# Moving the inverse transform's results back one row a DMA, with the last two units on the SyncE and ScalarE queues

## The chip, the cores and the metric

The kernel runs on all 8 cores of one Trainium2 chip, with no communication between them: each core handles 4 of the 32 images. The metric is the device time in microseconds of the slowest core.

## The reference

Input x is (32, 64, 56, 56) float32. Two blocks are computed.

```
x = x + (batch_norm(conv3x3(sign(LN_c(x)), binary weights)) + LN_c(x))   # layer norm over channels first
t = tokens of x (image, 3136, 64)
t = t + STU(LN(t))          # one of four branches, picked by argmax; sequence cut to T, T/2, T/4 or T/8
STU(u) = sum over 16 filters k:  causal FFT convolution of u with filter k, times a 64x64 matrix (plus and minus parts)
         + three delayed copies of u, each times a 64x64 matrix
```

The FFT length is 4096. The kernel computes the second block in the frequency domain: a transform of the tokens, one 64x64 complex matrix per frequency, and the transform back.

## The kernel before

`convolve_and_prepare` runs the layer norm, the convolution, the first step of the token transform and the preparation of the per-frequency matrices. It takes roughly the first 120 us. `mix_frequencies`, where the change lies, does the rest.

The frequencies are cut into 64 slots (two rows each, real and imaginary: 128 rows), 4 slots to a unit, so 16 units (NUNIT) of two tiles (UNIT_TILES) of four rows. The token index is split in 32 residues a (NA) and 98 blocks b.

Each unit u goes through these stages. The PE order is the list made by `frequency_chunks`; unit u's transform, unit u-1's mixing and unit u-2's transform back are interleaved in it.

- SyncE (SP) loads the transform matrix `fwd` (128 KB, L982) and the unit's signals `z_in` (two DMAs of 128 KB, L991); now and then it stores 16 rows of signals (512 KB, L996) to DRAM for later units.
- TensorE transforms them into `x_bank` (L1053); ScalarE copies them to `xs`.
- TensorE builds the unit's frequency matrices in 16 chunks of a ring of five PSUM banks (L1059); ScalarE and VectorE save them to `hf`.
- TensorE mixes: 256 small matmuls (L1079). VectorE saves the result to `y_sb` (L1172; it lies in the tile `xn`, so the profile calls it xn).
- `move_y` on SP (L1007) moves `y_sb` to `yt`, four DMAs of 128 KB, one for each image, each from 32 partitions to all 128.
- TensorE transforms back (`back`, L1091) after waiting for `y_moved` and `inv_loaded`; VectorE copies the bank to `wf` (L1189). `wf` is 128 partitions (row r of 4, residue a of 32) by two tiles by 256 floats.
- GpSimd (POOL) moves each tile of `wf` to four rows of `w_in` (L1041): 128 partitions of 1 KB are gathered into 4 partitions of 32 KB. That is one DMA a tile, two a unit, 32 in all, counted on `w_moved`. Before it copies into `wf` again, VectorE waits for the move of two units earlier.
- When all 128 rows of `w_in` are there, `last_step` (L1108) makes 16 outputs of 8 matmuls each; every one contracts over all 128 rows. VectorE adds each to x (L1185), and SP stores x in two DMAs (L1030).

At the end, with unit 15: its mixing is saved, SP moves its y, TensorE runs `back` for unit 14 and then for unit 15, VectorE copies each to `wf`, POOL moves four tiles, and only then can `last_step` begin. ScalarE has nothing left in this stretch.

SP works through its list in order: at step u a store (u even, to u = 10), the load of unit u+2, the y move of unit u-1, the `inv` load of unit u.

Of the kernel before, what the change touches and what calls it, by code (L numbers as in the profile page):

```python
# [28 lines left out]
NIMG = ALL_IMG // NCORES  # L29
# [8 lines left out]
NA = 32  # L38
# [5 lines left out]
TILE_SLOTS = 2  # L44
NTILE = NSLOT // TILE_SLOTS
UNIT_SLOTS = 4
UNIT_TILES = UNIT_SLOTS // TILE_SLOTS
NUNIT = NSLOT // UNIT_SLOTS
# [817 lines left out]
PARTS = 4  # L866
# [7 lines left out]
NIMG_ORDER = (0, 2, 1, 3)  # L874
# [37 lines left out]
def mix_frequencies(nc, d, keep):  # L912
# [5 lines left out]
    with ExitStack() as own:  # L918
        def sb(name, shape, dt=F32):
            return own.enter_context(nc.sbuf_tensor(name, shape, dt))  # L920

        def sem(name):
            return own.enter_context(nc.semaphore(name))
# [3 lines left out]
        inv = [sb(f"inv{i}", [128, UNIT_SLOTS, 64]) for i in range(2)]  # L927
# [11 lines left out]
        x, m_sta, v_mov, w_in = keep["x"], keep["m_sta"], keep["v_mov"], keep["w_in"]  # L939
# [4 lines left out]
        y_sb = [t.rearrange("p (g r s e) -> p g r s e", g=NG, r=2, e=CH) for t in moves[0:2]]  # L944
        yt = [t.rearrange("p (i s e) -> p i s e", i=NIMG, e=CH) for t in moves[2:4]]
        wf = [sb(f"wf{i}", [128, UNIT_TILES, NIMG * CH]) for i in range(2)]
# [3 lines left out]
        y_moved = [sem(f"y_moved{i}") for i in range(2)]  # L950
        w_moved = [sem(f"w_moved{i}") for i in range(2)]
# [3 lines left out]
        packed_done = sem("packed_done")  # L955
        saved = {e: sem("saved_by_" + e) for e in ("act", "dve")}
        out_pairs = d["out"].rearrange("(q i) c h w -> q (i c) (h w)", i=2)
        block = own.enter_context(nc.Block())

        def wait_saved(eng, *chunk):  # L960
            e, n = place[chunk]
            eng.wait_ge(saved[e], n)
# [10 lines left out]
        def wait_ready(eng, *chunk):  # L973
            eng.wait_ge(chunk_ready, at[chunk] + 1)

        def wait_mixed(eng, u, g):
            eng.wait_ge(mix_ready, NG * u + g + 1)

        @block.sync
        def _(sp):  # L980
            def load(u):
                sp.dma_start(fwd[u % 2][:].rearrange("p t n -> p (t n)"), d["c_both"][u]  # L982
                             ).then_inc(z_loaded[u % 2], 16)
                n = u // Z_UNITS
                if n:
                    sp.wait_ge(z_stored[n % 2], 16 * ((n + 1) // 2))
                else:
                    sp.wait_ge(keep["first_stored"], 16 * NTOK)
                for t in range(UNIT_TILES):
                    row = 2 * (UNIT_SLOTS * u + TILE_SLOTS * t)  # L990
                    sp.dma_start(z_in[u % 2][:, t, :], d["signals"][row:row + 2 * TILE_SLOTS].rearrange("p a n -> (p a) n")  # L991
                                 ).then_inc(z_loaded[u % 2], 16)

            def store_signals(n):
                rows = slice(Z_ROWS * n, Z_ROWS * n + Z_ROWS)
                sp.dma_start(d["signals"][rows].rearrange("p a n -> p (a n)"),  # L996
                             w_in[rows].rearrange("p a n -> p (a n)")).then_inc(z_stored[n % 2], 16)

            def load_inv(u):
                sp.dma_start(inv[u % 2][:].rearrange("p s n -> p (s n)"), d["c_inv"][u]).then_inc(inv_loaded[u % 2], 16)  # L1000

            def move_y(u):
                wait_saved(sp, "mix", u, PARTS - 1)
                if u >= 2:
                    wait_ready(sp, "inv", u - 2, 0)
                for i in range(NIMG):
                    sp.dma_start(yt[u % 2][:, i].rearrange("p s e -> p (s e)"),  # L1007
                                 y_sb[u % 2][NIMG_ORDER[i]:128:NIMG].rearrange("p g r s e -> p (g r s e)")
                                 ).then_inc(y_moved[u % 2], 16)

            for u in range(2):
                load(u)
            store_signals(1)
            for u in range(2):
                load_inv(u)
            for u in range(NUNIT):
                if u % Z_UNITS == 0 and u // Z_UNITS + 2 < NUNIT // Z_UNITS:
                    store_signals(u // Z_UNITS + 2)
                if u + 2 < NUNIT:
                    sp.wait_ge(x_ready, u + 1)  # L1020
                    load(u + 2)
                if u >= 1:
                    move_y(u - 1)
                if u >= 2:
                    wait_ready(sp, "inv", u - 2, 0)
                    load_inv(u)
            move_y(NUNIT - 1)
            for q in range(NPAIR):
                wait_saved(sp, "out", q, NTOK - 1)
                sp.dma_start(out_pairs[q], x[q][:]).then_inc(out_stored, 16)  # L1030
            sp.wait_ge(out_stored, 16 * NPAIR)

        @block.gpsimd
        def _(pool):
            for t in (xs_all[0], packed, xs_all[1]):
                nc.gpsimd.memset(t[:], 0.0).then_inc(zero_columns, 1)
            for u in range(NUNIT):
                wait_saved(pool, "inv", u, 0)
                for t in range(UNIT_TILES):
                    row = 2 * (UNIT_SLOTS * u + TILE_SLOTS * t)  # L1040
                    pool.dma_start(w_in[row:row + 2 * TILE_SLOTS].rearrange("p a n -> p (a n)"), wf[u % 2][:, t]  # L1041
                                   ).then_inc(w_moved[u % 2], 16)

        @block.tensor
        def _(pe):
# [56 lines left out]
            def last_step(q, c, bank):  # L1102
                if (q, c) == (0, 0):
                    for s in range(2):
                        pe.wait_ge(w_moved[s], 16 * UNIT_TILES * (NUNIT // 2))
                for j in range(ACH):
                    a = ACH * c + j
                    mm = nc.tensor.matmul(bank[:, NB * j:NB * j + NB], w_in[:, a, 128 * q:128 * q + 128],  # L1108
                                          keep["last"][:, a // MASKG, 0:NB], start=True, stop=True)
                mm.then_inc(chunk_ready, 1)  # L1110

            for (stage, u, k), _ in chunks:
# [8 lines left out]
                n = at[stage, u, k]  # L1121
# [37 lines left out]
        def saver(eng, name, copy):  # L1159
            for chunk in order[name]:  # L1160
                stage, u, k = chunk
                if stage == "xs":
                    save_signals(eng, name, copy, u, k)
                    if (u, k) == (0, X_COPIES // 2 - 1):
                        pack_signals(eng, copy, lambda dst, src: nc.scalar.activation(dst, src, ACT.Copy, scale=-1.0))
                    continue
                if stage == "mix":
                    g = k // 2
                    wait_mixed(eng, u, g)
                    if u >= 2:  # L1170
                        eng.wait_ge(y_moved[u % 2], 16 * NIMG * (u // 2))
                    copy(y_sb[u % 2][:, g], mixed[:, g, :].rearrange("p (s r e) -> p r s e", r=2, e=CH)  # L1172
                         ).then_inc(saved[name], 1)
                    continue
                wait_ready(eng, *chunk)
                bank = ring[:, at[chunk] % RING, :]
                if stage == "h":
                    if u >= 2:
                        wait_mixed(eng, u - 2, NG - 1)
                    copy(hf[u % 2][:, :, :, 4 * k:4 * k + 4], bank.rearrange("p (e r f) -> p f r e", r=2, f=UF)  # L1180
                         ).then_inc(saved[name], 1)
                elif stage in ("xt", "out"):
                    v = x[u][:].rearrange("p (b a) -> p b a", a=NA)[:, :, ACH * k:ACH * k + ACH]
                    y = bank[:, 0:ACH * NB].rearrange("p (a b) -> p b a", a=ACH)
                    nc.vector.tensor_tensor(v, y, v, ALU.add).then_inc(saved[name], 1)  # L1185
                else:
                    if u >= 2:
                        eng.wait_ge(w_moved[u % 2], 16 * UNIT_TILES * (u // 2))
                    copy(wf[u % 2].rearrange("p t n -> p (t n)"), bank).then_inc(saved[name], 1)  # L1189

        @block.scalar
        def _(act):
            saver(act, "act", lambda dst, src: nc.scalar.activation(dst, src, ACT.Copy))  # L1193

        @block.vector
        def _(dve):
            saver(dve, "dve", nc.vector.tensor_copy)
# [59 lines left out]
```

## Time and profile before

| | |
|---|---|
| three runs, us | 358.6, 363.75, 369.94; median 363.75 |
| profiled execution, us | 359.17 |
| span of its slowest core (core 0), us | 357.4 |
| spans of the other cores, us | 342.5 to 355.3 |
| PE busy | 284.4 us, 80% |
| DVE busy | 211.0 us, 59% |
| ACT busy | 180.6 us, 51% |
| POOL busy | 76.5 us, 21% |
| hardware DMA queue | 26018 packets, 35.84 MB, 47.0% of 16 engines |
| software DMA queue (GpSimd's) | 4608 packets, 4.25 MB, 9.9% |
| first to last w_in move, start | 147.57 to 326.89 us |
| first matmul of last_step | 334.41 us |

The profiled execution's own time is 1.77 us more than its span. It is one of the two quicker of the executions shown. The engines' shares are averages over stages: what counts for the change is the stretch from 147 us on, in which `w_in` is moved, and the 25 us before `last_step`.

### The profile page before, as it was taken

To read this page: it belongs to the slowest core of one execution; us is meant where nothing else is said; L and a number is where in the kernel's file an instruction comes from. 1 tells how busy PE (TensorE), PEld (TensorE's weight loads), DVE (VectorE), ACT (ScalarE), POOL (GpSimd) and SP (SyncE) were. 2 spreads that over 40 slices of the span, in tenths; PEclk is the share of its full clock that TensorE was granted. 3 is DMA by queue.
4 is the path that set the end of the run, shared out by engine and by line. 5 is a ranking of instruction groups with operands and counts; after the bars stand their busy time and mean duration, and the time that the engine had idled before them with its cause. 6 is when DMAs were issued, how large, how long until landed. Compare 5 with 4: busy or idle time off the path is not lost.

```text
span 357.4 us, 9511 instructions; the slowest of 8 cores (342.5 to 357.4 us)
## 1 busy us (share of the span) xinstructions
PE 284.4 (80%) x4043; PEld 220.6 (62%) x4043; DVE 211.0 (59%) x338; ACT 180.6 (51%) x291; POOL 76.5 (21%) x73
## 2 busy tenths in 40 slices
PE   0969859979989889979669979679798989560592
PEld 0555359836933778868557768567587878440592
DVE  1867796997590766657437557537565667340162
ACT  0789981648264777646527546526564657000000
POOL 4400550994632400110101111011011101120000
PEclk9999997998996999999989999989999999986599
DMA  7995800040002978494928796939867753643034
GB/s 167 295 324 202 216 0 2 14 90 4 0 0 42 165 146 152 113 210 56 118 60 160 148 186 74 117 86 182 118 109 144 105 91 73 117 68 35 5 155 206
DMA packets 30668, 40.69 MB, mean 114 GB/s; under 512 B 7184, under 2 KB 27634, under 8 KB 30130
## 3 DMA queue, kind: packets, MB, share of 16 engines
q1 hardware_dynamic: 26018, 35.84, 47.0%
q0 software_dynamic: 4608, 4.25, 9.9%
q8 instruction: 32, 0.52, 0.7%
q14 instruction: 10, 0.08, 0.1%
HBM read 18.06 MB, written 8.45 MB: 74 GB/s over the span
## 4 chain that ended last, share of the span: by engine, by line
PE 52%; issue 9%; DMA 2%; DVE 2%; ACT 1%; POOL 0%; POOLq 0%
PE mixed L1079 18%; PE ring L1059 18%; PE x_bank L1053 5%; PE ring L1091 5%; PE ring L1108 5%; DMA w_in<-wf 2%; PE ring L1098 2%; DVE xn L1172 1%; ACT hf L1193 0%; ACT packed L1193 0%; DVE xs L1144 0%; DVE wf L1189 0%; POOL w_in L1041 0%; ACT xs L1193 0%; DVE x L1185 0%
## 5 line engine op out<-in xcount | busy, mean ns | idle before, releaser
L1193 ACT ACTIVATE hf<-ring 128x512 f32<-128x512 f32 x131 | 71.8, 596 | 75.3 <-PE ring L1059 75.0
L1180 DVE COPY hf<-ring 128x512 f32<-128x512 f32 x125 | 81.0, 685 | 48.4 <-PE ring L1059 48.4
L1059 PE MATMUL ring<-v_mov,m_sta 128*128 128x128 f16 x1024 | 71.2, 222 | 9.0 <-issue 7.6
L1079 PE MATMUL mixed<-hf,xs 128*32 128x128 f32 x2046 | 70.8, 277 | 7.2 <-issue 7.2
L1059 PEld LDWEIGHTS ring<-v_mov,m_sta 128*128 128x128 f16 x1024 | 60.7, 99 | 19.8 <-issue 13.9
L1079 PEld LDWEIGHTS mixed<-hf,xs 128*32 128x32 f32 x2046 | 53.1, 110 | 15.0 <-issue 9.0
L1041 POOL DMA_DIRECT2D w_in<-wf x32 | 22.3, 702 | 184.1 <-DVE wf L1189 178.7
L1193 ACT ACTIVATE xs<-x_bank 64x256 f32<-64x256 f32 x62 | 37.8, 609 | 1.8 <-PE x_bank L1053 0.7
L1185 DVE TENSOR_TENSOR x<-ring,x 128x392 f32<-128x392 f32 x32 | 17.5, 563 | 31.5 <-PE ring L1108 20.8
L1172 DVE COPY xn<-mixed 128x512 f32<-128x512 f32 x32 | 22.1, 692 | 13.6 <-PE mixed L1079 13.6
L426 PE MATMUL ring_b<-signs_padded,conv_w 128*128 128x448 bf16 x126 | 26.5, 371 | 3.5 <-DVE x L800 3.5
L1091 PE MATMUL ring<-xn,inv 128*64 128x256 f32 x128 | 18.4, 406 | 12.8 <-issue 9.0
L1108 PE MATMUL ring<-last_masked,w_in 128*128 128x98 f32 x128 | 16.5, 297 | 13.7 <-DMA w_in<-wf 13.7
L436 PE MATMUL ring_b<-ident_center,x 128*98 128x128 f32 x128 | 23.4, 352 | 4.7 <-DVE x L800 4.7
L436 PEld LDWEIGHTS ring_b<-ident_center,x 128*98 128x98 f32 x128 | 23.0, 267 | 5.3 <-DVE x L800 5.3
L1108 PEld LDWEIGHTS ring<-last_masked,w_in 128*128 128x128 f32 x128 | 16.4, 213 | 13.8 <-issue 13.8
L585 POOL TENSOR_TENSOR xn<-xn,stat 98x1024 f32<-98x1024 f32 x8 | 17.2, 2178 | 27.4 <-DVE stat L189 27.4
L426 PEld LDWEIGHTS ring_b<-signs_padded,conv_w 128*128 128x128 bf16 x126 | 12.5, 101 | 17.1 <-DVE x L800 4.7
L1189 DVE COPY wf<-ring 128x512 f32<-128x512 f32 x16 | 11.1, 692 | 19.0 <-PE ring L1091 19.0
L411 PE MATMUL ring_a<-x,ident_center 128*128 128x448 f32 x28 | 13.8, 649 | 9.0 <-DMA x<-in_x 9.0
L1091 PEld LDWEIGHTS ring<-xn,inv 128*64 128x64 f32 x128 | 8.6, 141 | 18.3 <-issue 10.3
L1053 PEld LDWEIGHTS x_bank<-fwd,z_in 128*128 128x128 f32 x128 | 16.0, 196 | 5.8 <-issue 5.2
(115 smaller groups left out, 294.9 us busy)
## 6 DMA issues: line engine op xcount, KB each, us to landing
xn<-xn SPq DMA_DIRECT2D x64, 128.0 KB, 2.7
z_in<-signals_scratch SPq DMA_DIRECT2D x32, 128.0 KB, 6.9
w_in<-wf POOLq DMA_DIRECT2D x32, 128.0 KB, 8.4
signals_scratch<-w_in SPq DMA_DIRECT2D x7, 512.0 KB, 7.9
out_dram<-x SPq DMA_DIRECT2D x2, 1568.0 KB, 5.9
w_in<-in_c_fwd SPq DMA_DIRECT2D x4, 512.0 KB, 14.3
fwd<-in_c_both SPq DMA_DIRECT2D x16, 128.0 KB, 6.9
inv<-in_c_inv SPq DMA_DIRECT2D x16, 128.0 KB, 8.0
```

Source lines behind the costliest of these rows:

```text
L426: mm = nc.tensor.matmul(bank[:, 0:CW], conv_w[:, t, :], pad[q][:, row:row + CROWS, t % 3:t % 3 + WID], start=(t == 0), stop=(t == 8))
L436: mm = nc.tensor.matmul(bank[0:NB, 128 * j:128 * j + 128], x[q][:, ACH * c + j:TOK:NA], center_of, start=True, stop=True)
L1041: pool.dma_start(w_in[row:row + 2 * TILE_SLOTS].rearrange("p a n -> p (a n)"), wf[u % 2][:, t]).then_inc(w_moved[u % 2], 16)
L1053: mm = nc.tensor.matmul(out[:, q, :, t, :], z_in[u % 2][:, t, 128 * q:128 * q + 128], fwd[u % 2][:, t, :], start=True, stop=True)
L1059: mm = nc.tensor.matmul(bank[:, 128 * i:128 * i + 128], m_sta[:, 4 * k + i, :], v_mov[:, 2 * UF * u:2 * UF * u + 2 * UF], start=True, stop ...
L1079: mm = nc.tensor.matmul(out[32 * j:32 * j + 32, s], sta, hf[u % 2][:, f], start=(h == 0), stop=(h == HALVES - 1), tile_position=(0, 32 * j))
L1091: mm = nc.tensor.matmul(bank[64 * sl:64 * sl + 64, 256 * t:256 * t + 256], inv[u % 2][:, s, :], yt[u % 2][:, :, s, :], start=True, stop=Tr ...
L1108: mm = nc.tensor.matmul(bank[:, NB * j:NB * j + NB], w_in[:, a, 128 * q:128 * q + 128], keep["last"][:, a // MASKG, 0:NB], start=True, sto ...
L1172: copy(y_sb[u % 2][:, g], mixed[:, g, :].rearrange("p (s r e) -> p r s e", r=2, e=CH)).then_inc(saved[name], 1)
L1180: copy(hf[u % 2][:, :, :, 4 * k:4 * k + 4], bank.rearrange("p (e r f) -> p f r e", r=2, f=UF)).then_inc(saved[name], 1)
L1185: nc.vector.tensor_tensor(v, y, v, ALU.add).then_inc(saved[name], 1)
L1193: saver(act, "act", lambda dst, src: nc.scalar.activation(dst, src, ACT.Copy))
```

## The change

A new helper `move_w_rows` moves one tile row by row: four DMAs of 32 KB, each from 32 partitions of `wf` (1 KB in each) to one partition of `w_in`. GpSimd issues eight of these a unit for units 0 to 13. For units 14 and 15 tile 0 goes on SP's queue and tile 1 on ScalarE's, on semaphores of their own (`tail_moved`). `move_y` becomes a helper too; for unit 15 SP moves images 0 and 1, ScalarE 2 and 3. The bytes moved are the same.

```diff
+        tail_moved = [sem(f"tail_moved{i}") for i in range(2)]
...
+        def move_y(eng, u, images):
+            wait_saved(eng, "mix", u, PARTS - 1)
+            if u >= 2:
+                wait_ready(eng, "inv", u - 2, 0)
+            for i in images:
+                eng.dma_start(yt[u % 2][:, i].rearrange("p s e -> p (s e)"),
+                              y_sb[u % 2][NIMG_ORDER[i]:128:NIMG].rearrange("p g r s e -> p (g r s e)")
+                              ).then_inc(y_moved[u % 2], 16)
+
+        def move_w_rows(eng, u, t, moved):
+
+            wait_saved(eng, "inv", u, 0)
+            for r in range(2 * TILE_SLOTS):
+                row = 2 * (UNIT_SLOTS * u + TILE_SLOTS * t) + r
+                eng.dma_start(w_in[row:row + 1], wf[u % 2][NA * r:NA * r + NA, t]).then_inc(moved[u % 2], 16)
...
                 if u >= 1:
-                    move_y(u - 1)
+                    move_y(sp, u - 1, range(NIMG))
...
-            move_y(NUNIT - 1)
+            move_y(sp, NUNIT - 1, (0, 1))
+            for u in (NUNIT - 2, NUNIT - 1):
+                move_w_rows(sp, u, 0, tail_moved)
             for q in range(NPAIR):
                 wait_saved(sp, "out", q, NTOK - 1)
...
-            for u in range(NUNIT):
-                wait_saved(pool, "inv", u, 0)
+            for u in range(NUNIT - 2):
                 for t in range(UNIT_TILES):
-                    row = 2 * (UNIT_SLOTS * u + TILE_SLOTS * t)
-                    pool.dma_start(w_in[row:row + 2 * TILE_SLOTS].rearrange("p a n -> p (a n)"), wf[u % 2][:, t]
-                                   ).then_inc(w_moved[u % 2], 16)
+                    move_w_rows(pool, u, t, w_moved)
...
                     for s in range(2):
-                        pe.wait_ge(w_moved[s], 16 * UNIT_TILES * (NUNIT // 2))
+                        pe.wait_ge(w_moved[s], 16 * 2 * UNIT_SLOTS * (NUNIT // 2 - 1))
+                        pe.wait_ge(tail_moved[s], 16 * 2 * UNIT_SLOTS)
...
                     if u >= 2:
-                        eng.wait_ge(w_moved[u % 2], 16 * UNIT_TILES * (u // 2))
+                        eng.wait_ge(w_moved[u % 2], 16 * 2 * UNIT_SLOTS * (u // 2))
...
         def _(act):
             saver(act, "act", lambda dst, src: nc.scalar.activation(dst, src, ACT.Copy))
+            move_y(act, NUNIT - 1, (2, 3))
+            for u in (NUNIT - 2, NUNIT - 1):
+                move_w_rows(act, u, 1, tail_moved)
```

## Rows read from the trace of the kernel before

**Rows 1.** Timeline, core 0, the end: start, length, engine, line, operation, count [idle before]
```profile
309.62 2.46 SPq L1007 DMA_DIRECT2D xn<-xn  x4
314.74 1.97 PE L1091 MATMUL ring<-xn,inv 128*64 128x256 f32 x8 [5.07 <-issue]
316.76 0.69 DVE L1189 COPY wf<-ring 128x512 f32<-128x512 f32 x1 [6.22 <-PE ring L1091]
317.75 1.37 POOL L1041 DMA_DIRECT2D w_in<-wf  x2 [11.59 <-DVE wf L1189]
319.96 0.69 DVE L1189 COPY wf<-ring 128x512 f32<-128x512 f32 x1 [0.20 <-PE ring L1091]
320.95 0.69 POOL L1041 DMA_DIRECT2D w_in<-wf  x1 [1.83 <-DVE wf L1189]
326.89 0.70 POOL L1041 DMA_DIRECT2D w_in<-wf  x1 [5.25 <-issue]
334.41 16.50 PE L1108 MATMUL ring<-last_masked,w_in 128*128 128x98 f32 x128 [13.67 <-DMA w_in<-wf]
```

**Rows 2.** DMA view, 328 to 333 us: the last tile's move alone, 40 slices
```profile
GB/s 0 2 39 37 0 66 0 0 0 0 0 66 66 98 131 66 66 0 66 33 33 0 33 66 0 33 0 33 33 33 33 0 33 0 0 0 0 0 0 0
DMA packets 144, 0.13 MB, mean 27 GB/s; under 512 B 112, under 2 KB 112, under 8 KB 144
q0 software_dynamic: 144, 0.13, 21.8%
```

**Rows 3.** DMA view, 294 to 296 us: no w_in packets in flight
```profile
q1 hardware_dynamic: 432, 0.39, 59.1%
```

**Rows 4.** DMA view, 212 to 213 us: a store of signals begins
```profile
DMA packets 129, 0.61 MB, mean 607 GB/s; under 512 B 16, under 2 KB 113, under 8 KB 113
q1 hardware_dynamic: 128, 0.59, 543.6%
```

**Rows 5.** Timeline, GpSimd: moves of units 0 and 13
```profile
147.57 1.73 POOL L1041 DMA_DIRECT2D w_in<-wf  x2 [26.42 <-DVE wf L1189]
...
304.78 1.37 POOL L1041 DMA_DIRECT2D w_in<-wf  x2 [8.68 <-DVE wf L1189]
```

**Rows 6.** Windows, one unit and thirteen: us, busy by engine, clock, DMA share, GB/s
```profile
211.30:221.30 10.00, 10.00 (x211) 8.25 (x209) 7.14 (x11) 6.66 (x12) 1.33 (x2) 1.00 0.98 120
147.60:304.80 157.20, 135.19 (x2704) 110.41 (x2702) 93.14 (x143) 87.08 (x156) 18.18 (x27) 0.98 0.75 120
```

**Rows 7.** DMA view, 205 to 207 us: w_in move beside other traffic
```profile
q1 hardware_dynamic: 193, 0.17, 93.9%
q0 software_dynamic: 32, 0.04, 16.2%
```

**Rows 8.** DMA view, issues starting 294.7 to 295.3, then 306 to 307: median us to landing
```profile
xn<-xn SPq DMA_DIRECT2D x1, 128.0 KB, 2.1
inv<-in_c_inv SPq DMA_DIRECT2D x1, 128.0 KB, 2.6
...
inv<-in_c_inv SPq DMA_DIRECT2D x1, 128.0 KB, 9.5
```

**Rows 9.** Timeline, TensorE: stalls inside a unit
```profile
173.03 0.68 PE L1059 MATMUL ring<-v_mov,m_sta 128*128 128x128 f16 x9 [3.09 <-issue]
...
258.22 0.51 PE L1059 MATMUL ring<-v_mov,m_sta 128*128 128x128 f16 x6 [2.30 <-issue]
```

**Rows 10.** Timeline, SyncE: stores of signals, and loads right behind one
```profile
159.45 0.45 SPq L996 DMA_DIRECT2D signals_scratch<-w_in  x1
...
212.12 6.66 SPq L991 DMA_DIRECT2D z_in<-signals_scratch  x2
...
240.56 1.02 SPq L996 DMA_DIRECT2D signals_scratch<-w_in  x1
```

**Rows 11.** Source view of L1041: forms (ns min/median/max) and landing
```profile
L1041 POOL DMA_DIRECT2D w_in<-wf x32: 688/691/1015, 147.6 to 326.9; - x32
DMA to landing us min/median/max: 4.3/8.4/15.2
```

More of the change, by code:

```diff
@@ L1000, in load_inv @@
                 sp.dma_start(inv[u % 2][:].rearrange("p s n -> p (s n)"), d["c_inv"][u]).then_inc(inv_loaded[u % 2], 16)
[L1002 to L1009, printed above, removed]
             for u in range(2):
```

## The prediction

> **What bounds the kernel now.** I read three things in this order: the end of the timeline, the DMA view of one move on its own, and the steady stretch window by window.
>
> The end first. Unit 15's y move is issued at 309.62 us, TensorE transforms unit 14 back at 314.74 us, and VectorE saves units 14 and 15 at 316.76 and 319.96 us. GpSimd issues unit 14's two tiles at 317.75 us, unit 15's first at 320.95 us and its second only at 326.89 us, after 5.25 us in which it waits for nothing that the profile names. `last_step` starts at 334.41 us, 13.67 us late, released by that last move [rows 1]. So from 320.65 us (319.96 + 0.69) to 334.41 us the w_in moves alone set the time. Of these 13.8 us the unexplained gap is 5.25, and the last tile's own way 7.4 to 7.5 (326.89 to 334.41).
>
> What does one move cost in itself? The last tile has the DMA engines to itself. Its packets fill 36 of 40 slices of 0.125 us, 4.5 us for 0.13 MB: 29 GB/s. They hold 21.8% of 16 engines for 5 us, that is 17.4 engine-us, so 3.9 engines were busy at once [rows 2]. Four engines, four destination rows, and all four together only 29 GB/s, 7 each. Is 7 GB/s what an engine can do? No: in a stretch without these moves 432 packets (0.39 MB) cost 59.1% of 16 engines for 2 us, 18.9 engine-us, or 44 ns for about 1 KB: over 20 GB/s an engine [rows 3]. The second case of few rows is the store of signals, which reads 16 rows of `w_in`: 128 packets cost 543.6% of 16 engines for 1 us, 87 engine-us, of which 113 small ones take 5. The other 15 take 5.4 us each for 32 KB, 6 GB/s an engine [rows 4]. Both fit a limit that four neighbouring rows share, of 24 to 29 GB/s, whichever engines serve them.
>
> The Trainium skill's SBUF — State Buffer (section Door 1: The DMA port swizzle) has the same limit: partitions 0 to 3 lie behind one port of about 27 GB/s, and so on in fours. The rows here agree, with 29 and 24 GB/s. The Trainium skill speaks against this change there: by it a tile's four rows share one port however they are issued.
>
> Third, the steady stretch. From unit 0's w_in move to unit 13's, 147.57 to 304.78 us, there are 13 units in 157.2 us, 12.1 each [rows 5]. A unit on which nothing comes late takes 10.0 us, all of it TensorE's, and the DMA engines are marked busy 98% of it [rows 6]. That is not 98% of their capacity: beside a w_in move 193 hardware packets (0.17 MB) hold the engines 93.9% of 2 us, 156 ns each instead of 44 [rows 3, 7]. A transfer that takes 2.1 to 2.6 us otherwise needs 9.5 us then [rows 8]. An engine that stands before a crowded row holds up what is queued behind it. TensorE also stalls five times inside a unit, 2.2 to 3.1 us each, 13.5 us in all, released by nothing shown [rows 9].
>
> **Part 1: the rows of units 0 to 13 on GpSimd.** The bytes and destination stay; a row's 32 KB now comes from 32 partitions into one. The trace has no such DMA, so I bound it. If a row is spread over all engines, its time is a quarter of the tile's: 4.5 / 4 = 1.12 us, and a unit's eight rows take 9.0 us. In the old form the two tiles of a unit could run beside each other, on different rows and different engines. Now they follow each other in one queue, and every engine has a share of every row, so all 16 stand before the same four rows at a time. Bounds: 4.5 us a unit if the two tiles still overlapped (nothing lost), 9.0 if not. I take 9.0, since rows of one queue are served in order.
>
> The rest of the traffic of a unit: y 512 KB, inv 128, fwd 128, z_in 256, together 1 MB or 64 packets an engine, at 44 ns [rows 3] 2.8 us. Over 13 units that is 37 us, less 2 for the two last without loads. Stores of signals: four of the seven fall into the stretch, 159.45 to 240.56 us [rows 10], at 5.4 us of all engines [rows 4]: 22 us. The sum is 13 x 9.0 + 35 + 22 = 174 us of DMA in a stretch that now lasts 157.2: **+17**. Were the stores wholly hidden, 152 us, it would be nothing; were the 13.5 us of TensorE stalls to come on top, since all engines and not a half of them are held, +30. I take +16. By the 27 GB/s of the Trainium skill's SBUF — State Buffer, an estimate, a row would take 1.2 us and the 13 units 125 us instead of 117: the stretch 182, +25.
>
> GpSimd's own time: 32 issues took 0.69 us each, at most 1.02 [rows 11]; eight are 5.5 to 8.1 us of a 10.0 us unit. It has nothing else to do, so this costs nothing while an issue stays under 1.25 us. A row gathers a quarter of the pieces, so I expect less than 0.69. VectorE's next copy into `wf` waits for rows of two units earlier, about 20 us; landings up to 15.2 us already pass [rows 11]. If the queue falls behind, that wait is where it shows, and behind it stand VectorE's saves of the matrices, then TensorE. On SP what falls behind are the loads: next to a store two z_in issues already held SP for 6.66 us [rows 10].
>
> **Part 2: the end.** SP issues y in 2.46 us for four [rows 1]; shared with ScalarE, whose saves are finished, 1.2 us is saved at issue. But unit 13's rows now hold all engines from about 306 to 315 us, exactly when y of 14 and 15 move. Against the gain of 1.2 I set a loss of up to 3; taken: +1.
>
> Then the last two units. An issue costs 0.6 us on SP (2.46 / 4 [rows 1]), four for each tile on each of two engines, 2.4 us, beside the transfers. Unit 14 is saved at 317.45 us, 0.1 us on: first bytes about 1.6 us later (2.1 us landing [rows 8] less 0.5 us of data). Tiles 0 and 1 lie in different fours of rows and in two queues, so they share the time: 4.5 us, until 323.6. Unit 15 follows at once, another 4.5: 328.1, and `last_step` about 328.4 instead of 334.4: **-6**. Lower bound, if the queues do not mix and the four tiles follow each other: 317.5 + 1.6 + 18 = 337, +3. I take -6, since hardware packets kept passing beside GpSimd's in the old trace [rows 7]. The odd 5.25 us gap of GpSimd's 32nd issue is gone whatever its cause; it is inside the -6.
>
> ScalarE gets waits on VectorE's saves with nothing queued behind them; TensorE's two extra waits end with the last row. Edits without a price.
>
> **Sum.** +16 + 1 - 6 = +11 on the profiled execution's 359.2: 370. The median shown (363.75) lies 4.6 above the profiled one, the quickest run 0.6 below it; I add most of that gap and forecast **374 us**. About 2% (7 us) is what a measurement of this kernel tells from no change.
>
> **Rivals.**
>
> A. The middle is hidden, only the end counts. For: stores and loads are needed two units later, and windows at 98% DMA share still ran at 10.0 us [rows 6]. Against: 9.0 us on all engines in a 10.0 us unit leaves 1.0 for 2.8 of other work. Time: 359.2 + 1 - 6 = 354, or 358 with the gap to the median. Within 2%.
>
> B. Faster by over 2%: spreading frees the middle. If what delays y, loads and TensorE's stalls is the half of the engines that a tile holds in 4 KB pieces for 5 to 10 us, smaller pieces on all let others pass. The 13.5 us of stalls [rows 9] would go, part of it at least 8: 354 - 8 to 354 - 13.5, 341 to 346, 350 with the gap. It decides when a row takes clearly under 1.12 us, that is when the four-row limit is not one. Against it stand both kinds of few-row traffic [rows 2, 4].
>
> C. A row is not spread at all. One contiguous row in one partition may be handed to one engine. The middle then stays as it is (about 1.6 us a row at 20 GB/s), and on SP and ScalarE 16 rows at 1.6 us share an engine or two, 13 to 26 us: 317.5 + 1.6 + 13 to 26, 332 to 345. Time 357 to 370. The Trainium skill's DMA: Bandwidth & Descriptors (section Why a DMA increments its semaphore by 16 and not by 1) has a rule for it: the number of engines is the largest up to 16 that divides both slowest dimensions. Rows 2, with 3.9 engines for four rows, agree with it; by it the new 32 by 1 rows get 16.
>
> D. GpSimd becomes the bound: an issue costs a fixed amount over 1.25 us. At 1.5 us a unit takes 12 us against 10.0, filled up where it is 12.1 now: 370 to 390.
>
> **Chances.** Forecast (DMA-bound middle) 0.51, A 0.25, B 0.14, C 0.07, D 0.03. The forecast's own range is 364 to 395: +5 where most stores are hidden, +30 with the stalls and little won at the end. The whole range, 351 to 395, takes in A, most of C and the edge of B. Faster by over 2%: 0.15 (B, a little of A). Within 2%: 0.33 (A, most of C, the forecast's low edge). Slower: 0.52.
>
> **What would show it.** Right: units with and without a store 11.5 to 15 us apart by GpSimd's moves, a DMA share near 1 there, a unit's eight rows in about 9 us, SP issues stretched as the 6.66 us pair, VectorE's wf copy or TensorE's `back` late; `last_step` 7 to 9 us after the last wf save instead of 13.8. Wrong: units still 10.0 us with y landing in 2 to 3 us (B or A), or packets of 16 KB and more on one engine (C), or GpSimd busy nearly all the time (D). The most fragile number is the 9.0 us: if one row's four-partition limit is weaker for writes from 16 engines, the middle is free and the kernel is faster.

## The result and the profile after

The changed kernel took 366.35 us in the median of four runs (364.5 to 368.41), beside 364.93 us for the kernel before in four (358.6 to 369.94). The ratio is 1.015, 95% interval 1.008 to 1.021: slower by more than its own noise, but by less than 2%. The profiled execution took 364.5 us. In some executions of any of these kernels the cores of one half of the chip or of both run some per cent longer at a lower clock; the ratios leave such slow executions out, but the profiled ones of tail only and middle only (below) are among them.

The engine and queue parts of the page of the changed kernel (queue: packets, MB, share of 16 engines):

```profile
span 362.7 us, 9609 instructions; the slowest of 8 cores (346.8 to 362.7 us)
PE 289.3 (80%) x4043; PEld 225.7 (62%) x4043; DVE 211.1 (58%) x338; ACT 180.2 (50%) x291; POOL 109.2 (30%) x153
q1 hardware_dynamic: 26114, 35.84, 53.2%
q0 software_dynamic: 3584, 3.68, 9.1%
q10 hardware_dynamic: 672, 0.52, 0.8%
```

DVE and ACT do what they did; PE is busy 289.3 us with the same 4043 instructions that took 284.4. The new queue q10 is ScalarE's. In q1 the same 35.84 MB that held 47.0% of the engines now hold 53.2%: beside the rows SP's packets became slower. (The alternate order below has 51.4% and is much quicker, so this share alone does not tell the time.)

Source view of the line that issues the rows (forms: duration in ns, minimum, median, maximum; first and last start):

```profile
L994 POOL DMA_DIRECT2D w_in<-wf x112: 496/496/833, 145.3 to 316.9; - x112
L994 SPq DMA_DIRECT2D w_in<-wf x8: 503/592/1262, 327.4 to 333.8; - x8
L994 ACTq DMA_DIRECT2D w_in<-wf x8: 513/665/1252, 327.4 to 334.1; - x8
DMA to landing us min/median/max: 2.7/6.7/12.2
```

GpSimd needs 0.50 us an issue where it needed 0.69 [rows 11]: eight cost 4.0 us of a unit, so GpSimd is far from the bound.

The window from unit 0's first row to unit 13's first row on core 6 (columns as in rows 6), and TensorE's longest idle times (in total, times, longest):

```profile
145.30:313.50 168.20, 143.10 (x2737) 115.97 (x2738) 93.16 (x143) 87.02 (x156) 51.16 (x104) 0.93 0.84 112
PE ring L1098 <- issue: 13.6, 3, 7.6
PE ring L1066 <- issue: 9.6, 3, 5.5
PE mixed L1086 <- issue: 8.3, 4, 2.7
PE ring L1116 <- DMA w_in<-wf: 7.7, 1, 7.7
```

Thirteen units took 168.2 us on this core, 12.9 each, against 157.2 in rows 6. The DMA share rose from 0.75 to 0.84 while the rate fell from 120 to 112 GB/s. TensorE's clock matters too: its matmuls took 143.10 us at a mean granted clock of 0.93, against 135.19 at 0.98, which is 7.9 of the 11.0 us. (These are two different cores; the means over all cores follow.) The last wait, that of `last_step` for `w_in`, fell from 13.67 to 7.7 us.

The end, in the timeline of the same core:

```profile
316.93 1.17 SPq L985 DMA_DIRECT2D xn<-xn  x2
316.93 1.45 ACTq L985 DMA_DIRECT2D xn<-xn  x2
324.62 1.98 PE L1098 MATMUL ring<-xn,inv 128*64 128x256 f32 x8 [7.65 <-issue]
327.37 6.99 SPq L994 DMA_DIRECT2D w_in<-wf  x8
331.23 0.69 DVE L1197 COPY wf<-ring 128x512 f32<-128x512 f32 x1 [1.22 <-PE ring L1098]
339.67 16.84 PE L1116 MATMUL ring<-last_masked,w_in 128*128 128x98 f32 x128 [7.67 <-DMA w_in<-wf]
```

TensorE now waits 7.65 us for unit 14's y, where it waited 5.07 [rows 1]; from the last wf save (331.92) to `last_step` it is 7.75 us, where it was 13.8.

One core is a poor witness: a kernel's cores differ by 15 us in one execution. The stages of all eight, worked out from the traces' start times (the end of the wf save of unit 0 to that of unit 13; unit 15's y issue to the end of its wf save; that to the first matmul of `last_step`), as means in us. The spans in the last column are means over the cores and over seven, four and six executions:

| kernel | middle | y 15 to wf 15 | wf 15 to last_step | span |
|---|---|---|---|---|
| before | 154.2 | 11.4 | 12.9 | 353.3 |
| changed | 161.6 | 13.0 | 7.2 | 356.1 |
| tail only (below) | 156.2 | 12.9 | 8.2 | 350.7 |

So the end gave 5.7 us, the y moves took 1.6 back, and the middle took more than the rest: 7.4 us in these two executions. The spans over several executions say about 5 (356.1 less 350.7), though the changed kernel's runs and the others are not from one session.

What TensorE did in the middle says what kind of loss it is. Its matmuls took 136.1 us before and 140.0 in the changed kernel, at mean granted clocks of 0.97 and 0.95 (means of stretches at the full and at half the clock): 3.9 of the 7.4 us. Its idle time grew from 18.1 to 21.6 us. Before `back`, where a late y would show, it fell from 9.8 to 8.4; before the matrix and mixing matmuls it rose from 8.3 to 13.3. These are means over the eight cores.

### The profile page after: what moved, and what is told of

It reads as the page before. It is cut to its first block, busy times and chain, and to the rows that moved or that the text cites. A ratio compares the mean times of both kernels' runs of the same rounds, so it can differ in the third digit from the quotient of the medians.

```text
span 362.7 us, 9609 instructions; the slowest of 8 cores (346.8 to 362.7 us)
## 1 busy us (share of the span) xinstructions
PE 289.3 (80%) x4043; PEld 225.7 (62%) x4043; DVE 211.1 (58%) x338; ACT 180.2 (50%) x291; POOL 109.2 (30%) x153
## 3 DMA queue, kind: packets, MB, share of 16 engines
q1 hardware_dynamic: 26114, 35.84, 53.2%
q0 software_dynamic: 3584, 3.68, 9.1%
## 4 chain that ended last, share of the span: by engine, by line
PE 54%; issue 9%; DMA 2%; DVE 1%; ACT 1%; ACTq 0%
PE mixed L1086 19%; PE ring L1066 18%; PE ring L1098 6%; PE x_bank L1060 6%; PE ring L1116 5%; PE ring L1105 2%; DMA w_in<-wf 2%; ACTq L994 0%; DVE xn L1180 0%; ACT xs L1201 0%; ACT hf L1201 0%; DVE x L1193 0%; DVE xs L1152 0%; ACT packed L1201 0%; DVE wf L1197 0%
## 5 line engine op out<-in xcount | busy, mean ns | idle before, releaser
L994 POOL DMA_DIRECT2D w_in<-wf x112 | 55.1, 500 | 143.5 <-DVE wf L1197 143.2
L1066 PE MATMUL ring<-v_mov,m_sta 128*128 128x128 f16 x1024 | 72.8, 225 | 11.0 <-issue 9.6
L1086 PE MATMUL mixed<-hf,xs 128*32 128x128 f32 x2046 | 72.2, 282 | 8.3 <-issue 8.3
L1066 PEld LDWEIGHTS ring<-v_mov,m_sta 128*128 128x128 f16 x1024 | 62.3, 101 | 21.7 <-issue 15.9
L1086 PEld LDWEIGHTS mixed<-hf,xs 128*32 128x32 f32 x2046 | 54.2, 112 | 16.3 <-issue 10.4
L1098 PE MATMUL ring<-xn,inv 128*64 128x256 f32 x128 | 21.5, 458 | 14.9 <-issue 13.6
L426 PE MATMUL ring_b<-signs_padded,conv_w 128*128 128x448 bf16 x126 | 24.8, 354 | 3.2 <-DVE x L800 3.2
L1060 PEld LDWEIGHTS x_bank<-fwd,z_in 128*128 128x128 f32 x128 | 17.8, 216 | 9.2 <-issue 8.7
L1060 PE MATMUL x_bank<-fwd,z_in 128*128 128x128 f32 x128 | 21.1, 315 | 0.1
```

What stands on the lines that cost most here:

```text
L426: mm = nc.tensor.matmul(bank[:, 0:CW], conv_w[:, t, :], pad[q][:, row:row + CROWS, t % 3:t % 3 + WID], start=(t == 0), stop=(t == 8))
L994: eng.dma_start(w_in[row:row + 1], wf[u % 2][NA * r:NA * r + NA, t]).then_inc(moved[u % 2], 16)
L1060: mm = nc.tensor.matmul(out[:, q, :, t, :], z_in[u % 2][:, t, 128 * q:128 * q + 128], fwd[u % 2][:, t, :], start=True, stop=True)
L1066: mm = nc.tensor.matmul(bank[:, 128 * i:128 * i + 128], m_sta[:, 4 * k + i, :], v_mov[:, 2 * UF * u:2 * UF * u + 2 * UF], start=True, stop ...
L1086: mm = nc.tensor.matmul(out[32 * j:32 * j + 32, s], sta, hf[u % 2][:, f], start=(h == 0), stop=(h == HALVES - 1), tile_position=(0, 32 * j))
L1098: mm = nc.tensor.matmul(bank[64 * sl:64 * sl + 64, 256 * t:256 * t + 256], inv[u % 2][:, s, :], yt[u % 2][:, :, s, :], start=True, stop=Tr ...
```

## The experiments

Two theories were tested. **Crowding**: four neighbouring rows of `w_in` are one shared limit, whatever engines write them, and an engine that stands before it holds up what is queued behind it. **Form**: the cost is in the number of DMAs, the engines of one DMA, gathering 1 KB pieces, or splitting the end over queues.

### Tail only

```
             for u in range(NUNIT - 2):
-                for t in range(UNIT_TILES):
-                    move_w_rows(pool, u, t, w_moved)
+                wait_saved(pool, "inv", u, 0)
+                for t in range(UNIT_TILES):     # one DMA a tile, as before
```

> Units 0 to 13 are moved as in the kernel before (one DMA a tile); only the end is the changed kernel's. Theory (four neighbouring rows of w_in share a limit of about 29 GB/s, and a queue that holds all 16 engines before one such group slows everything else): the middle returns to the length it has before (13 units in about 154 us, mean of the cores, against 162 in the changed kernel), the w_in wait at the end stays at about 7.3 us against 12.9, and unit 13's tiles hold up y of 14 and 15 as before. Total: 5 to 6 us less than the kernel before, ratio 0.984. Rival (the middle is longer in the changed kernel for a reason outside these rows, or the gain at the end is paid back by splitting y over two queues): ratio 1.00 or more.

Measured: 359.74 us in the median of ten, ratio 0.993 (0.987 to 0.999). The sign is as expected, the size less than half. In its profiled execution the w_in wait is 8.2 us (7.1 to 9.2 over the cores), and y to wf 12.9, as long as in the changed kernel (13.0) although unit 13 is moved in whole tiles. I had expected it to be as before. The new end is not its cause by itself: middle only (next) has the old end and 12.7 us, and the kernels with spread rows (below) that split y in the same way have 10.9. The cores of one execution differ by up to 4 us in this stage, so what lengthens it is not shown.

### Middle only

```
-            move_y(sp, NUNIT - 1, (0, 1))
-            for u in (NUNIT - 2, NUNIT - 1):
-                move_w_rows(sp, u, 0, tail_moved)
+            move_y(sp, NUNIT - 1, range(NIMG))
...
+            for u in range(NUNIT - 2, NUNIT):   # on GpSimd, one DMA a tile
...
-            move_y(act, NUNIT - 1, (2, 3))
-            for u in (NUNIT - 2, NUNIT - 1):
-                move_w_rows(act, u, 1, tail_moved)
```

> Units 0 to 13 row by row on GpSimd, units 14 and 15 and unit 15's y as in the kernel before. Theory: the middle costs its 7 us (mean of the cores) and nothing is won at the end, ratio 1.02 to 1.03. Rival (the cost is in the split of the end over two queues): ratio 1.00 and the middle at 154 us.

Inconclusive: the four runs lie between 358.69 and 370.71 us and give no ratio; the quickest has a mean span of 354.8 us beside 353.3. Its profiled middle was 155.9 us, not 161.6 with the same instructions, so this middle varies by some 6 us from one execution to the next. Tail only, with whole tiles, had 156.2. So the stage times of single executions show neither the size of the middle's loss nor its sign. What shows the sign is the pair of ratios, 1.015 for the changed kernel and 0.993 for tail only: their intervals lie apart, and the form of the middle is the only difference.

Against my expectation something was won at the end: 8.7 us of w_in wait in place of 12.9, with the same four whole tiles on GpSimd. The gap before GpSimd's last issue [rows 1] (3.6 to 5.5 us over the cores in the kernel before) is gone on all eight cores, although GpSimd has issued 116 DMAs here and 32 there. So the number of DMAs is not its cause, and what is stays open. It also suggests that most of what the changed end wins (12.9 to 7.2) is this gap, and only some 1.5 us the two queues.

### Spread rows: the kernel before, with a tile's rows 4 apart

```
+    s2 = s2.reshape(NROW // 16, 4, 4, 128).transpose(0, 2, 1, 3).reshape(NROW, 128)
...
-                    row = 2 * (UNIT_SLOTS * u + TILE_SLOTS * t)
-                    pool.dma_start(w_in[row:row + 2 * TILE_SLOTS]..., wf[u % 2][:, t]
+                    first = Z_ROWS * (u // Z_UNITS)
+                    row = first + UNIT_TILES * (u % Z_UNITS) + t
+                    pool.dma_start(w_in[row:first + Z_ROWS:4]..., wf[u % 2][:, t]
```

> The kernel before, one DMA a tile on GpSimd, but the four rows of a tile lie 4 apart in w_in (rows are permuted inside each group of 16, and the constant of the last step with them), so no two engines of one DMA write to the same four neighbouring rows. Theory (shared limit of neighbouring rows): a 4 KB packet takes 150 to 250 ns instead of about 500, a tile lands in about 3 us in place of 8.4 (median), hardware transfers beside it keep near 50 ns a packet, the wait at the end falls from 12.9 to about 8 us or less, and the whole is 5 to 12 us faster, ratio 0.97 to 0.985. Rival (the limit belongs to gathering 1 KB pieces or to using only four engines, not to which rows are written): packets stay near 500 ns, nothing changes, ratio 1.00.

Measured: 331.44 us, ratio 0.916 (0.910 to 0.921): the theory's direction, but a gain of about 8% where it had said 1.5 to 3. Nothing but the destination rows differs, and with them a constant table. The queues and core 0's window (148.4 to 285.0 us, unit 0 to unit 13):

```profile
q1 hardware_dynamic: 26018, 35.84, 42.1%
q0 software_dynamic: 4608, 4.25, 5.9%
148.40:285.00 136.60, 131.87 (x2712) 108.27 (x2713) 92.98 (x144) 86.73 (x156) 18.20 (x26) 1.00 0.58 139
```

The source view of its w_in line, two of its TensorE waits, and the groups of the same two lines on the page of the kernel before (the last number is the idle time put down to "issue"), with the instruction queue's line there:

```profile
DMA to landing us min/median/max: 3.5/4.7/7.3
PE ring L1061 <- issue: 3.2, 2, 1.7
PE mixed L1081 <- issue: 1.3, 3, 0.6
...
L1059 PE MATMUL ring<-v_mov,m_sta 128*128 128x128 f16 x1024 | 71.2, 222 | 9.0 <-issue 7.6
L1079 PE MATMUL mixed<-hf,xs 128*32 128x128 f32 x2046 | 70.8, 277 | 7.2 <-issue 7.2
q8 instruction: 32, 0.52, 0.7%
```

The same 4608 packets hold 5.9% of the engines of a shorter span, where they held 9.9%; a tile lands in 4.7 us in the median instead of 8.4 [rows 11] (I had said 3); SP's packets went from 47.0 to 42.1%. The middle is 135.9 us on the mean, 10.45 a unit, against a floor of 10.0 [rows 6]: 18 us of the 154 were crowding. TensorE's idle time in the middle fell from 18.1 to 4.1 us on the mean, and its matmuls from 136.1 to 131.8 us at a granted clock of 1.00. Form is out as the cause of these: engines, pieces and number are the old kernel's.

Part of that idle time are TensorE's stalls with no releaser shown: in the lines above 4.5 us in all, where the same two lines had 14.8 before (7.6 and 7.2). The packets tell what they may be. Queue q8 carries packets of kind "instruction", 16 KB each. In the kernel before, the eight cores have 17 stalls over 1.5 us before matrix and mixing matmuls between 145 and 316 us, and every one ends 1.3 to 1.9 us after a q8 packet has ended; such packets come some 7 us apart, so by chance one or two would. TensorE seems to have waited for its own instructions, which share the DMA engines with the data. No run tests this by itself.

### Two apart: half the crowding

```
+    s2 = s2.reshape(NROW // 8, 2, 4, 128).transpose(0, 2, 1, 3).reshape(NROW, 128)
...
+                    row = 2 * UNIT_SLOTS * u + t
+                    pool.dma_start(w_in[row:row + 2 * UNIT_SLOTS - 1:2]..., wf[u % 2][:, t]
```

> The kernel before, whole tiles on GpSimd, with a tile's rows 2 apart: each tile covers two groups of four neighbouring rows with two rows in each, instead of one group with four (before) or four groups with one (spread). Theory (a group of four is one shared limit): 4 KB packets between those two, mean 330 to 400 ns against 493 and 269, and a time between the two, ratio 0.93 to 0.97. Rival (only strictly next rows disturb each other, or the stride itself matters): the same as either of them.

Measured: 346.33 us, ratio 0.945 (0.934 to 0.957). The queue's share:

```profile
q0 software_dynamic: 4608, 4.25, 8.9%
w_in<-wf POOLq DMA_DIRECT2D x32, 128.0 KB, 7.1
```

Four rows in a group, two, one: 496, 401 and 272 ns a 4 KB packet (means of the packets in the traces of all cores), landing 8.4, 7.1 and 4.7 us, middle 154, 147 and 136 us, ratio 1, 0.945, 0.916. The packet mean is 1 ns over the expected 330 to 400. The effect goes by how many rows of a DMA share a group. Counted over a whole unit, eight rows lie in two groups both here and in the kernel before; it is the spread inside one DMA that differs.

### The changed kernel in another order of issue

```
-                for t in range(UNIT_TILES):
-                    move_w_rows(pool, u, t, w_moved)
+                wait_saved(pool, "inv", u, 0)
+                for r in range(2 * TILE_SLOTS):
+                    for t in range(UNIT_TILES):
+                        row = 2 * (UNIT_SLOTS * u + TILE_SLOTS * t) + r
+                        pool.dma_start(w_in[row:row + 1], ...)
```

> The changed kernel with another order of issue on GpSimd: tile 0 row 0, tile 1 row 0, tile 0 row 1 and so on, instead of four rows of tile 0 and then four of tile 1. Theory: neighbouring DMAs now write to different groups of four rows, so two groups are served at a time and a unit's rows take nearer 5 to 6 us than 9; the middle shrinks from 162 to 154 to 158 us, ratio 0.99 to 1.005 against the kernel before. Rival (112 DMAs in place of 28 cost by their number, or through all engines taking part): as the changed kernel, 1.015.

Measured: 333.52 us, ratio 0.922 (0.917 to 0.927), far under my 0.99 to 1.005: the middle is 135.9 us where I had said 154 to 158. The same 112 DMAs with the same bytes to the same rows; only each next one goes to another group. Its window and its issues:

```profile
146.80:283.80 137.00, 131.98 (x2728) 108.23 (x2730) 92.89 (x144) 86.74 (x156) 51.35 (x104) 1.00 0.84 137
w_in<-wf POOLq DMA_DIRECT2D x112, 32.0 KB, 5.1
```

This is the cleanest of the runs on the change itself: rows one a DMA are not dear, rows of one group in a run are. The DMA share is 0.84 in this window and 0.84 in the changed kernel's, at 137 GB/s against 112. The share tells nothing; the rate does. From the first to the last row packet of a unit it takes 9.8 us in the changed kernel (median of 14 units on 8 cores) and 8.2 us here, 6.8 in the kernel before, 4.9 with spread tiles.

This run also shows what is not yet understood. The 1 KB packets of SP's queue took 85 ns on the mean in the middle of the kernel before, 115 in the changed kernel, 57 with spread tiles and 87 here; yet this kernel's middle is as short as that with spread tiles and 18 us shorter than the old one. So neither the time of the mean packet nor the time that a unit's rows take sets the time of the middle. What does follow it is TensorE: 3.9 us idle here, at a clock of 1.00.

### Rows one a DMA, spread

```
-                row = 2 * (UNIT_SLOTS * u + TILE_SLOTS * t) + r
+                row = Z_ROWS * (u // Z_UNITS) + 4 * r + UNIT_TILES * (u % Z_UNITS) + t
```

> The changed kernel, row by row in its own order, with only the destinations permuted: rows issued one after another lie 4 apart, so no two neighbouring DMAs write to the same four rows, at the end too. Theory: like the alternate order or a little better, middle 134 to 137 us for 13 units, ratio 0.91 to 0.925 against the kernel before. Rival (112 DMAs through all engines cost something of their own that alternating hid): above 0.93.

Measured: 334.86 us, ratio 0.917 (0.908 to 0.926), middle 134.7 us: as expected in the middle. At the end it waited 12.1 us for `w_in`, longer than the changed kernel's 7.2.

### Spread tiles in the middle, the changed end with spread rows

The spread tiles on GpSimd for units 0 to 13, and the edit just shown for the end.

> Whole tiles to spread rows on GpSimd for units 0 to 13, and the changed kernel's end (rows, two queues, y of unit 15 split) with spread rows. If the changed end adds to the spread rows what it gave by itself (5.6 us of w_in wait on the mean), 325 to 327 us, ratio 0.90. If what it won was only the crowding at the end, which spreading removes too, it is the same as spread tiles alone, 331 us, ratio 0.915.

Measured: 333.8 us, ratio 0.913 (0.904 to 0.922). The second expectation by its number, but not by its reason: the changed end lost here against the old end with spread tiles, 12.0 us of w_in wait against 6.4. The middle is the shortest of all, 132.7 us. Its timeline:

```profile
290.15 5.93 SPq L995 DMA_DIRECT2D w_in<-wf  x8
290.16 6.12 ACTq L995 DMA_DIRECT2D w_in<-wf  x8
293.01 0.69 DVE L1202 COPY wf<-ring 128x512 f32<-128x512 f32 x1 [0.38 <-PE ring L1103]
305.96 14.27 PE L1121 MATMUL ring<-last_masked,w_in 128*128 128x98 f32 x100 [12.18 <-DMA w_in<-wf]
```

The issues are done at 296.3, and ten microseconds pass until `last_step`, so the end is not bound by issuing. In the permuted order the two queues, in step, write rows 4r and 4r+1: the same group at the same time. In the changed kernel's end SP's and ScalarE's rows lie in two groups. Sixteen rows one group at a time are 16 x 1.12 = 18 us by the estimate from rows 2; it took 15.8 from the first issue. That is the crowding theory's account. A run with ScalarE's rows in a rotated order, which would have tested it by itself, was not made.

### Spread tiles everywhere, whole tiles at the end

```
+            eng.dma_start(w_in[row:first + Z_ROWS:4]..., wf[u % 2][:, t]).then_inc(moved[u % 2], 16)
```

> As the last one, but at the end each tile is one DMA of 128 KB, tile 0 on SyncE's queue and tile 1 on ScalarE's. SP's and ScalarE's issues fall from 8 each (some 0.6 us apiece) to 2 each. If the end is bound by issuing, the wait between the last wf save and last_step falls to 4 to 5 us and the whole is 2 us under the row version; if both queues use the same four engines, it is 2 to 3 us over it.

Measured: 327.64 us, ratio 0.897 (0.889 to 0.906), the quickest kernel here. Its end:

```profile
291.29 5.31 SPq L995 DMA_DIRECT2D w_in<-wf  x2
295.29 0.69 DVE L1203 COPY wf<-ring 128x512 f32<-128x512 f32 x1 [1.35 <-PE ring L1104]
300.89 9.37 PE L1122 MATMUL ring<-last_masked,w_in 128*128 128x98 f32 x55 [4.16 <-DMA w_in<-wf]
```

On this core 4.9 us from the wf save (295.98) to `last_step`, 5.0 on the mean of the cores, less than half the row form's 12.0 at a quarter of the DMAs. The wait is the one expected of an end bound by issuing, but the run before shows that it was not; and the whole is 6 us under the row form, not 2. In this end all four rows of each DMA lie in four groups. Against spread tiles with the old end (0.916) the whole is 2% better: the wait is 1.4 us shorter (5.0 against 6.4) and the middle 1.7 (134.2 against 135.9), out of 3.4 us between the mean spans.

## Why the prediction was right or wrong

The time (366.35) lies in the range, and the direction, slower, was the one forecast. The forecast, 374, was too high: +11 us was forecast for the change, and 1.5% of 365 is +5.4. That it lies in the forecast's own range of 364 to 395 owes much to the width of that range, as its low edge is 2 us away, and the sum behind the largest term did not hold.

- **The limit of four rows** [rows 2, 4]: right, and stronger than I used it. Four kernels that change only which rows (spread tiles, two apart, spread rows) or in which order (alternate) show it; spreading gave 8%. The Trainium skill's SBUF — State Buffer (section Door 1: The DMA port swizzle) groups partitions in the same fours.
- **A unit's rows take 9.0 us, one group after the other**: right; 9.8 us in the trace.
- **The middle, +16: mis-sized, and for a wrong reason.** It measured +7 between the two profiles and about +5 over several executions. I added rows, other traffic and stores as if an engine did one at a time, and took that sum for the time of the middle. The alternate order refutes the sum: with rows that take 8.2 us a unit it gives 13 x 8.2 + 35 + 22 = 164 us, and the middle took 135.9. DMA work is not what fills the middle; the others pass between the rows, only slower. Where the loss of 7 us lies, the prediction had no term for: TensorE's stalls before its matrix and mixing matmuls (+5.0), and matmuls at a lower granted clock (+3.9), less 1.4 of shorter waits before `back`. The stalls stood in the upper bound alone, as +13.5. The other figure that I should have doubted is the base: I read units of 10.0 us as uncrowded, and the 157.2 us as what the rest needs. With spread tiles the middle is 136: the kernel before already paid 18 us for this same limit, and the change only raised that.
- **Unit 14's and 15's y, +1**: measured +1.6. The size was near, but the reason given (unit 13's rows) is not shown: tail only has 12.9 us with whole tiles, middle only 12.7 with rows. The number may be luck.
- **The end, -6**: -5.7 in the w_in wait, 7.2 us where 7 to 9 were named. By the run middle only, some 4 of these may be GpSimd's gap, which the -6 included. The run with two queues on one group waited 12.0, so the assumption that two queues on two groups share the time fits, though no run tests it alone.
- **GpSimd's issue**: under 0.69 expected, 0.50 found. Rival D is out.
- **Rival A**, the middle hidden: wrong by those 5 to 7 us. **Rival B**, faster by freeing the engines: wrong for this form. Its idea that TensorE's stalls can be won back was right, and its condition was too: they shrink to a third when the limit is not met. I gave it 14% and did not ask what else would lift the limit. **Rival C**, one engine a row: out, as the rows travel in 2 KB packets, sixteen to a row of 32 KB (3584 packets in q0, 1792 of them of 2 KB). By the rule of the Trainium skill's DMA: Bandwidth & Descriptors (section Why a DMA increments its semaphore by 16 and not by 1), the largest number up to 16 that divides both slowest dimensions, such a row gets 16 engines. The sixteen packets agree, though no row says which engine carried one.

What stays open: the exact cost of the rows in the middle, since one kernel's middle varies by about 6 us between executions; by which path crowded rows reach TensorE, as the alternate order frees it with packets no quicker than the old kernel's; what lengthens the y moves by 1.5 us; and what holds GpSimd's last issue.

## What to carry to other kernels

When a DMA writes or reads few partitions, look first at which ones. In this kernel rows that are written together were cheapest four apart, and where the consumer contracts over all rows a permutation of one constant pays for it. Spreading a transfer over more engines did not lift the limit at its destination here. The order of issue is a tool of its own: turning to another group of four with each next DMA won as much as permuting the rows. And the busy share of the DMA engines is no measure of room: take bytes per busy time beside an undisturbed stretch. A kernel that reads as "bound by DMA" may lose its time elsewhere: look at which waits of the busiest engine grew, and at its clock.

## What was not expected of the hardware

- The order of issue alone, with 112 DMAs of 32 KB to the same rows, moved the kernel from 1.015 to 0.922.
- Stalls of TensorE of up to 6.6 us that no semaphore explains, each ending 1.3 to 1.9 us after a 16 KB instruction packet in the kernel before, sank from 14.8 us to 4.5 on the slowest core when rows no longer crowded.
- GpSimd's issue of a DMA took 0.50 us for 32 pieces of 1 KB and 0.69 for 128: by these two figures most of it is fixed.
